# Query and key biases added by VectorE on the way out of PSUM, hi and lo halves made from SBUF by ScalarE and GpSimd

## The chip, the cores and the metric

The program runs on the 8 cores of one Trainium2 chip. Each core computes one element of the batch of 8 from start to end, without a word to the others. The metric is the device time of the slowest core in microseconds (us), the median over runs. "The profiled execution" is one more run, recorded by the hardware profiler; its trace is that of the slowest core, core 3.

## What is computed

Per batch element: x (256 rows of 128) and a context (512 rows of 96). Four blocks follow each other, each of them added to x through a gate:

```python
x = x + tanh(g_xattn[0]) * attention0(layernorm(x), ctx)     # 16 heads of 64, LoRA weights, 4 extra tokens
x = x + tanh(g_ffn[0])   * moe(layernorm(x))                  # 8 experts, the top 2 weighted
x = x + tanh(g_xattn[1]) * attention1(layernorm(x), ctx)      # 8 heads of 16, with biases
x = x + tanh(g_ffn[1])   * nodes(layernorm(x))                # six nodes, below
```

The change is in the last two blocks. Attention1 has `q = x @ Wq + bq`, `k = y @ Wk + bk`. The block of nodes is a chain of six small self-attentions over 256 rows, again 8 heads of 16:

```python
nodes = {-1: inputs}
for c in range(6):
    nsrc = min(c + 1, 5); s = c - nsrc
    q = ew[c, 0] * (nodes[c - 1] @ We[eq] + be[eq])
    k = ew[c, 1] * (nodes[s] @ We[ek] + be[ek])
    v = ew[c, 2] * (nodes[s + nsrc // 2] @ We[ev] + be[ev])
    o = mha(q, k, v, Wq[c], Wk[c], Wv[c], Wo[c])
    nodes[c] = act_w[c] * o + q
```

Node c needs the whole of node c-1 in its queries, so the six can't run beside each other.

## The kernel before

The program is written out by hand: for each engine one function that issues its instructions in order, with semaphores between engines. Attention1 and the six nodes are seven rounds r (r = 0 is attention1, r = c + 1 is node c), each in two steps t of 128 query rows, 14 steps `i = 2r + t` in all. A step is cut into units of scores of 128 x 512: 8 units (one head each) in round 0, where there are 512 keys, and 4 units (two heads each) in the rounds of nodes, where there are 256. What one step has:

- Queries (`queries`, L878). TensorE multiplies the folded weights with the rows, into PSUM bank 6 + t. Ahead of that it writes the bias there with a matmul of its own (L892, in round 0 L890), and the weights' matmul (L900) adds to it.
- The queries' two halves. TensorE takes single-pass operands (fp32r), which lose low bits. So the sum in PSUM is cut in a rounded hi part and the remainder lo. The 128 partitions hold two head groups of 64 rows. For each group a, ScalarE rounds the 64 rows out of PSUM (`q_hi_rows`, L1243), and VectorE writes PSUM minus hi in the other 64 partitions of the same tile `qs` (`q_lo_rows`, L1613; the profile calls the tile `parts`). So one matmul of 128 rows takes hi and lo together. Group a = 0 serves units 0 and 2, group a = 1 units 1 and 3.
- Scores (`r_scores`, L926), which wait for group a of `qs` (semaphore `qs_done`). VectorE takes the row maximum (L1621), ScalarE the exp with its row sum (`r_exp`, L1256). TensorE turns each unit of probabilities (`turn`, L938); VectorE copies the even units out (L1627), ScalarE the odd ones (`copy_odd`, L1262).
- Values and output. TensorE multiplies with the values (L963), VectorE spreads 1/sum (`widen`, L1647 and L1648), TensorE turns that too (L973), VectorE takes it out (`inverse`) and scales (`normalize`, L1660), TensorE multiplies with the output weights (`output`, L983), ScalarE adds the bias and stores the node (`node_out`, L1274).
- Keys of node c >= 1 (`node_keys`, L1001) are made one round ahead at the end of a step with t = 1: two bias matmuls (L1010) and two of the weights (L1012) into bank 4. ScalarE writes `k_low` (half of the partitions rounded, half zero, L1283), VectorE PSUM minus that (`key_mixed`, L1633), and SyncE spreads it with 8 transfers to the padded keys `kpad` (L433). Keys of node 0 (`first_keys`, L987, with bias matmuls at L993) come between round 0 and round 1.

The order on TensorE in one step i of the nodes: turn(i-1, 2); scores(i, 0); turn(i-1, 3); scores(i, 1); values and the turned sums of step i-1; scores(i, 2); output(i-1); turn(i, 0); scores(i, 3); queries(i+1); turn(i, 1); then `node_values` (t = 0) or `node_keys` (t = 1). So the end of each step runs inside the next one, and `queries(i+1)` needs the node rows of step i-1.

The order on ScalarE: copy_odd(i-1, 3), exp 0, exp 1, node_out(i-1), exp 2, the hi halves of i+1, copy_odd(i, 1), exp 3, and with t = 1 `k_low`. GpSimd has nothing to do in the steps.

Of the kernel before, what the change touches and what calls it, by code (L numbers as in the profile page):

```python
# [17 lines left out]
ALU = mybir.AluOpType  # L18
# [125 lines left out]
TAKE_COLUMNS_AT, TAKE_OUT_BIASES_AT = 5, 11  # L144
# [24 lines left out]
def build(nc, T, out):  # L169
    ctx = ExitStack()  # L170
    with ctx:
# [133 lines left out]
        bq_diag = probs[:, 3, 512:768].rearrange("p (g n) -> p g n", g=2)  # L305
# [4 lines left out]
        with ExitStack() as early:  # L310
# [3 lines left out]

        f_v = sb("f_v", [128, NODES])
# [20 lines left out]
            "zeroed values_zeroed kc_pads one_row_done be_scaled bq_diag_done k0_w_done k0_b_done b_lo_done raw_scaled q_full qt_done qs_done r_score r_max_done r_exp_done r_turned copied_even "  # L336
# [3 lines left out]
            "nk_full nk_low_done nk_mixed_done nk_pads nv_full nv_done "  # L340
# [100 lines left out]
        def _(pool):  # L441
# [114 lines left out]
            for t in range(TT):  # L556
                rstd_step(Z["x3_var"], Z["x3_rstd"], t)
            pool.wait_ge(Z["x3_rstd"], TT)
            for t in range(TT):
                rstd_step(Z["last_var"], Z["last_rstd"], t)  # L560

        @block.tensor
        def _(pe):
# [314 lines left out]
            def queries(i):  # L878
                r, t = divmod(i, TT)
                cols = slice(128 * t, 128 * t + 128)  # L880
                if r == 0:
                    pe.wait_ge(Z["bq_diag_done"], 1)
                else:
                    pe.wait_ge(Z["b_lo_done"], 1)
                    pe.wait_ge(Z["one_row_done"], 1)
                    pe.wait_ge(Z["node_done"], i - 1)
                for g in range(2):
                    at = ps[:, 6 + t, 128 * g:128 * g + 128]
                    if r == 0:
# [97 lines left out]
            def first_keys(t):  # L987
# [13 lines left out]
            def node_keys(c):  # L1001
# [5 lines left out]
                else:  # L1007
                    pe.wait_ge(Z["nk_mixed_done"], c - 1)
# [57 lines left out]
            output(1)  # L1066
            queries(2)
# [38 lines left out]
        def _(act):  # L1106
# [196 lines left out]
            node_out(0)  # L1303
            q_hi_rows(2)
            act.wait_ge(Z["zeroed"], 2)
            for t in range(TT):
# [5 lines left out]
                if t == 0:  # L1312
                    node_out(1)
# [4 lines left out]
            key_low(1)  # L1318
            for i in range(TT, STEPS):
# [548 lines left out]
```

## Time and profile before

| what | us |
|---|---|
| median of three runs | 285.88 |
| the three runs | 283.02, 285.88, 288.55 |
| the profiled execution | 283.91 |
| its span on core 3, from the first to the last instruction | 281.8 |
| around the span | 2.1 |
| spans of the 8 cores | 275.1 to 281.8 |

The span has 142 us of attention0 and experts, then some 38 us of attention1 (to about 180 us), then about 100 us of nodes. In the profile a line number is a line of the kernel before; PE is TensorE (PEld its weight loads), ACT ScalarE, DVE VectorE, POOL GpSimd, SP SyncE. PEclk, the granted clock, is a share of full speed.

### The profile page before, as it was taken

The numbers are of one execution on the slowest core, as the hardware profiler recorded it, in microseconds if no ns is written. First come the engines' busy times: TensorE is split into PE (matmuls) and PEld (weight loads), VectorE is DVE, ScalarE is ACT, GpSimd is POOL, SyncE is SP. The second block draws the span as 40 slices with busy tenths as digits, with TensorE's granted clock in tenths as the row PEclk, the third lists the DMA queues.
The fourth block names the chain that finished last, engine by engine and source line by source line (L and its number), as shares of the span: only waits on it lengthen the run. The fifth ranks groups of instructions, "written<-read, shape, count | busy, mean of one in ns | idle before, by whom it ended". The sixth has DMA issues, their size and how long they took to land.

```text
span 281.8 us, 5652 instructions; the slowest of 8 cores (275.1 to 281.8 us)
## 1 busy us (share of the span) xinstructions
PE 248.2 (88%) x1967; PEld 184.4 (65%) x1967; DVE 196.7 (70%) x475; ACT 172.4 (61%) x484; POOL 53.1 (19%) x70
## 2 busy tenths in 40 slices
PE   4896999999999997869995978779989898988974
PEld 1264656666767575869983856566777777766762
DVE  0377678858686647937659885668787869698774
ACT  0334586676563616537438864567888787888770
POOL 1069930440000292065012001000000000000001
PEclk9997999999999999999999999979999999999999
DMA  6993000000027199920000000030030302011000
GB/s 96 264 316 80 0 3 1 2 0 0 2 74 226 40 319 295 296 69 2 0 3 0 2 0 2 1 75 2 2 75 2 77 2 56 22 37 41 2 0 19
DMA packets 7563, 17.67 MB, mean 63 GB/s; under 512 B 1424, under 2 KB 5392, under 8 KB 7152
## 3 DMA queue, kind: packets, MB, share of 16 engines
q1 hardware_dynamic: 7536, 17.31, 22.2%
q8 instruction: 16, 0.26, 0.4%
q14 instruction: 11, 0.09, 0.1%
HBM read 13.51 MB, written 0.13 MB: 48 GB/s over the span
## 4 chain that ended last, share of the span: by engine, by line
PE 65%; DMA 12%; DVE 9%; ACT 7%; issue 5%; SPq 1%; POOL 0%; POOLq 0%; DVEq 0%; ACTq 0%
DMA raw<-in_raw 9%; PE ps L938 7%; PE ps L704 5%; PE ps L721 5%; PE ps L963 5%; PE ps L693 5%; PE ps L926 4%; PE ps L825 4%; ACT pq L1256 3%; PE ps L900 3%; PE ps L806 3%; DMA w_kvc<-in_ctxT 3%; DVE r_nm L1621 2%; PE ps L603 2%; PE ps L618 2%
## 5 line engine op out<-in xcount | busy, mean ns | idle before, releaser
L1256 ACT ACTIVATE pq<-ps,r_nm 128x256 f32<-128x256 f32 (+1 forms) x112 | 55.5, 506 | 4.8 <-DVE r_nm L1621 4.3
L938 PE MATMUL ps<-cst,pq 128*128 128x128 f32 x256 | 39.9, 279 | 10.3 <-ACT pq L1256 9.2
L1621 DVE TENSOR_REDUCE r_nm<-ps 128x2 f32<-128x512 f32 (+1 forms) x64 | 43.5, 685 | 6.9 <-PE ps L926 5.6
L938 PEld LDWEIGHTS ps<-cst,pq 128*128 128x128 f32 x256 | 29.8, 143 | 15.1 <-ACT pq L1256 13.6
L1154 ACT ACTIVATE pq<-ps,nm 128x508 f32<-128x508 f32 x32 | 22.0, 687 | 26.2 <-DVE nm L1449 26.1
L926 PE MATMUL ps<-kpad,parts 128*128 128x256 f32 (+1 forms) x112 | 30.8, 349 | 3.0 <-issue 2.3
L1627 DVE COPY w<-ps 128x512 f32<-128x512 f32 x32 | 21.8, 682 | 7.5 <-PE ps L938 7.3
L1262 ACT COPY w<-ps 128x512 f32<-128x512 f32 x32 | 18.8, 586 | 12.3 <-PE ps L938 11.8
L549 POOL TENSOR_TENSOR rstd<-var_e,cst 128x1 f32<-128x1 f32 x4 | 2.2, 550 | 123.3 <-DVE var_e L1666 123.3
L1256 ACT ACTIVATION_READ_ACCUMULATOR pq<-ps,r_nm 128x1 f32 x112 | 22.8, 204 | 0.0
L704 PE MATMUL ps<-cst,pq 128*128 128x128 f32 x128 | 20.3, 280 | 2.1 <-ACT pq L1154 2.1
L926 PEld LDWEIGHTS ps<-kpad,parts 128*128 128x128 f32 x112 | 17.6, 192 | 6.2 <-issue 5.9
L1449 DVE TENSOR_REDUCE nm<-ps 128x1 f32<-128x508 f32 x32 | 21.6, 675 | 0.0
L721 PE MATMUL ps<-probs,v 128*64 128x256 f32 x128 | 20.2, 402 | 0.0
L704 PEld LDWEIGHTS ps<-cst,pq 128*128 128x128 f32 x128 | 14.6, 144 | 8.0 <-ACT pq L1154 4.0
L1545 DVE SCALAR_TENSOR_TENSOR pq<-w_kvc,ps 128x512 f32<-128x512 f32 x16 | 11.0, 686 | 9.9 <-ACT w_kvc L1228 9.2
L825 PE MATMUL ps<-w,pq 128*128 128x128 f32 x128 | 16.6, 275 | 0.0
L693 PE MATMUL ps<-k_st,q_hi 128*128 128x512 f32 x32 | 15.5, 485 | 0.0
L825 PEld LDWEIGHTS ps<-w,pq 128*128 128x128 f32 x128 | 15.5, 192 | 0.0
L963 PE MATMUL ps<-w,n_v 128*32 128x128 f32 x384 | 15.5, 279 | 0.0
L1243 ACT CAST parts<-ps 64x256 fp32r<-64x256 f32 x28 | 10.3, 366 | 7.9 <-PE ps L900 7.5
L1457 DVE COPY probs<-ps 128x512 f32<-128x512 f32 x16 | 11.0, 687 | 5.8 <-PE ps L704 5.7
(237 smaller groups left out, 505.7 us busy)
## 6 DMA issues: line engine op xcount, KB each, us to landing
raw<-in_raw SPq DMA_DIRECT2D x1, 3840.0 KB, 25.5
kpad<-parts SPq DMA_DIRECT2D x40, 64.0 KB, 2.0
w<-in_w1T SPq DMA_DIRECT2D x1, 2048.0 KB, 9.5
w<-in_w2T SPq DMA_DIRECT2D x1, 2048.0 KB, 10.4
probs<-in_up SPq DMA_DIRECT2D x2, 512.0 KB, 9.5
kpad<-c_k SPq DMA_DIRECT2D x16, 64.0 KB, 6.2
w_qo<-in_w_qo SPq DMA_DIRECT2D x2, 256.0 KB, 8.4
w_qo<-in_w_qo SPq DMA_DIRECT2D x1, 512.0 KB, 11.3
```

The lines of the kernel that those rows point to most:

```text
L693: last = mm(ps[:, w % 2, :], q[:, h, 128 * t:128 * t + 128], k_st[:, h, :], start=(n == 0), stop=(n == 1))
L704: last = pe.transpose(ps[:, 2 + w % 2, 128 * k:128 * k + 128], pq[:, w % 4, 128 * k:128 * k + 128], ident)
L721: last = mm(ps[64 * s:64 * s + 64, bank, 0:N], v0[:, k, 64 * h:64 * h + 64], probs[:, h % 4, N * k:N * k + N], start=(k == 0), stop=(k == ...
L825: last = mm(ps[:, 4 + e % 4, c0:c0 + 128], hs[:, n % 3, h, 128 * t:128 * t + 128], w2T[:, c, :], start=(c % 4 == 0 and t == 0), stop=(c % ...
L926: last = mm(ps[:, score_bank(i, u), nk * n:nk * n + nk], qs[:, a, g, 128 * t:128 * t + 128], all_keys(r, 4 * g + j), start=True, stop=True)
L938: last = pe.transpose(ps[:, 2 + u % 2, 128 * n:128 * n + 128], pq[:, at % 4, 128 * n:128 * n + 128], ident)
L963: last = mm(ps[32 * j:32 * j + 32, 6 + t, 256:384], vals[:, k, 2 * j + half, :], r_probs[:, t, p0:p0 + 128], start=(r == 0 and half == 0 a ...
L1154: a.activation(pq[:, w % 4, 0:SM], ps[:, w % 2, 0:SM], ACT.Exp, bias=nm[:, t, h:h + 1], accum_out=a_sum[:, t, h:h + 1]).then_inc(Z["a_exp" ...
L1256: last = a.activation(pq[:, place % 4, nk * n:nk * n + nk], ps[:, score_bank(i, u), nk * n:nk * n + nk], ACT.Exp, bias=r_nm[:, t, h:h + 1] ...
L1449: v.tensor_reduce(nm[:, t, h:h + 1], ps[:, w % 2, 0:SM], AX.X, ALU.max, negate=True).then_inc(Z["a_max"], 1)
L1621: v.tensor_reduce(r_nm[:, t, 4 * g + at[0]:4 * g + at[-1] + 1], ps[:, score_bank(i, u), :].rearrange("p (n k) -> p n k", n=len(at)), AX.X, ...
L1627: v.tensor_copy(r_probs[:, i % TT, 512 * u:512 * u + 512], ps[:, 2 + u % 2, :]).then_inc(Z["copied_even"], 1)
```

## The change

The biases leave TensorE. VectorE adds them in one instruction as it copies the sum to SBUF (`q_add`, `key_add`, tiles `q_sum` and `k_sum`). ScalarE makes the hi half out of `q_sum`, and GpSimd the lo half (`q_split`). GpSimd makes both tiles of the keys of nodes 1 to 5 as well (`key_split`), in place of ScalarE and VectorE. On ScalarE the hi halves move behind exp 3. In the end of attention1, `widen`, `inverse` and `normalize` of step 0 and `out_biases` stand earlier, and `node_out(1)` stands ahead of the hi halves of step 2. The first keys keep their bias matmuls, but ahead of `queries(2)`.

```diff
-TAKE_COLUMNS_AT, TAKE_OUT_BIASES_AT = 5, 11
+TAKE_COLUMNS_AT, TAKE_OUT_BIASES_AT = 5, 9
...
@@ GpSimd
+            def q_split(i):
+                t = i % TT
+                cols = slice(128 * t, 128 * t + 128)
+                for a in range(2):
+                    rows, other = slice(64 * a, 64 * a + 64), slice(64 * (1 - a), 64 * (1 - a) + 64)
+                    pool.wait_ge(Z["qt_done"], 2 * i + a + 1)
+                    g.tensor_tensor(qs[other, a, :, cols], q_sum[rows, t, :, :], qs[rows, a, :, cols].bitcast(F32),
+                                    ALU.subtract).then_inc(Z["qs_done"], 1)
+                    pool.wait_ge(Z["qs_done"], 2 * i + a + 1)
+
+            def key_split(c):
...
+                g.tensor_scalar(k_low, k_sum, cst[:, C_LOROWS:C_LOROWS + 1], 0.0, ALU.mult, ALU.add).then_inc(Z["nk_low_done"], 1)
+                pool.wait_ge(Z["nk_low_done"], c)
+                g.tensor_tensor(k_mixed, k_sum, k_low.bitcast(F32), ALU.subtract).then_inc(Z["nk_mixed_done"], 1)
...
@@ TensorE
             def queries(i):
...
-                for g in range(2):
-                    at = ps[:, 6 + t, 128 * g:128 * g + 128]
-                    if r == 0:
-                        mm(at, bq_diag[:, g, :], ones[:], start=(g == 0), stop=False, skip_group_check=True)
-                    else:
-                        mm(at, b_parts[:, 0, 128 * g:128 * g + 128], one_row[:, r - 1:r].broadcast_to((64, 128)),
-                           start=(g == 0), stop=False, skip_group_check=True)
...
             def node_keys(c):
...
                 for g in range(2):
-                    mm(ps[:, 4, N * g:N * g + N], b_parts[:, 1, 128 * g:128 * g + 128], one_row[:, c:c + 1].broadcast_to((64, N)),
-                       start=(g == 0), stop=False, skip_group_check=True)
-                    last = mm(ps[:, 4, N * g:N * g + N], f_k[:, c, 128 * g:128 * g + 128], nodes[:, src, :], start=False, stop=True,
-                              skip_group_check=True)
+                    last = mm(ps[:, 4, N * g:N * g + N], f_k[:, c, 128 * g:128 * g + 128], nodes[:, src, :], start=True, stop=True)
...
             output(1)
+            first_bias(0)
+            first_bias(1)
             queries(2)
             first_keys(0)
@@ ScalarE
             def q_hi_rows(i):
...
-                act.wait_ge(Z["q_full"], i + 1)
-                for a_ in range(2):
-                    rows = slice(64 * a_, 64 * a_ + 64)
-                    a.copy(qs[rows, a_, :, 128 * t:128 * t + 128],
-                           ps[rows, 6 + t, 0:256].rearrange("p (g n) -> p g n", g=2)).then_inc(Z["qt_done"], 1)
+                t = i % TT
+                act.wait_ge(Z["q_sum_done"], i + 1)
+                for part in range(2):
+                    rows = slice(64 * part, 64 * part + 64)
+                    a.copy(qs[rows, part, :, 128 * t:128 * t + 128], q_sum[rows, t, :, :]).then_inc(Z["qt_done"], 1)
...
             node_out(0)
+            node_out(1)
             q_hi_rows(2)
...
                 r_exp(i, 2)
+                copy_odd(i, 1)
+                r_exp(i, 3)
                 if i + 1 < STEPS:
                     q_hi_rows(i + 1)
-                copy_odd(i, 1)
-                r_exp(i, 3)
-                if t == 1 and r + 1 < NODES:
-                    key_low(r + 1)
@@ VectorE
+            def q_add(i):
...
+                v.tensor_tensor(q_sum[:, t, :, :], ps[:, 6 + t, 0:256].rearrange("p (g n) -> p g n", g=2),
+                                bias.unsqueeze(2).broadcast_to((128, 2, 128)), ALU.add).then_inc(Z["q_sum_done"], 1)
...
             for s, (i, u) in enumerate(units):
+                if s == len(units) - 6:
+                    widen(0)
                 r_row_max(i, u)
...
+                if s == len(units) - 5:
+                    inverse(0)
                 if s == len(units) - 4:
-                    widen(0)
-                if s == len(units) - 3:
-                    inverse(0)
                     normalize(0)
...
-            key_mixed(1)
...
                 r_row_max(i, 2)
                 if t == 0 and 1 < r < NODES:
-                    key_mixed(r)
+                    key_add(r)
                 r_row_max(i, 3)
                 copy_even(i, 0)
                 if i + 1 < STEPS:
-                    q_lo_rows(i + 1)
+                    q_add(i + 1)
```

ScalarE in the second half of a node step with t = 1, before: exp 2 (two heads), the hi halves out of PSUM, copy_odd 1, exp 3, `k_low`.

```order
L1256 ACTIVATE pq,r_sum<-ps,r_nm 128x256 [waits r_turned,r_max_done]
L1256 ACTIVATE pq,r_sum<-ps,r_nm 128x256
L1243 CAST parts<-ps 64x2x128 [waits q_full]
L1243 CAST parts<-ps 64x2x128
L1262 COPY w<-ps 128x512 [waits r_turned]
L1256 ACTIVATE pq,r_sum<-ps,r_nm 128x256 [waits r_turned,r_max_done]
L1256 ACTIVATE pq,r_sum<-ps,r_nm 128x256
L1283 ACTIVATE parts<-ps,cst 128x512 [waits nk_mixed_done,nk_full]
```

The same place after the change; L1284 is the exp, L1290 copy_odd, L1272 the hi halves, `probs` is where `q_sum` lies.

```order
L1284 ACTIVATE pq,r_sum<-ps,r_nm 128x256 [waits r_turned,r_max_done]
L1284 ACTIVATE pq,r_sum<-ps,r_nm 128x256
L1290 COPY w<-ps 128x512 [waits r_turned]
L1284 ACTIVATE pq,r_sum<-ps,r_nm 128x256 [waits r_turned,r_max_done]
L1284 ACTIVATE pq,r_sum<-ps,r_nm 128x256
L1272 CAST parts<-probs 64x2x128 [waits q_sum_done]
L1272 CAST parts<-probs 64x2x128
```

The hi halves stood ahead of the copy and of exp 3 and now stand behind both, and the instruction for `k_low` is gone.

GpSimd from the end of the experts on, before: the first keys' weights, rstd, the first keys' bias, rstd, and in the nodes nothing until the last rstd.

```order
L541 TENSOR_SCALAR w_kvc<-w_kvc 128x512 [waits fw_done]
L454 TENSOR_TENSOR rstd<-var_e,cst 128x2 [waits ln_var2]
L553 TENSOR_SCALAR c_k<-b_parts 64x512 [waits b_lo_done]
L549 TENSOR_TENSOR rstd<-var_e,cst 128x1 [waits x3_var] x2
L549 TENSOR_TENSOR rstd<-var_e,cst 128x1 [waits last_var,x3_rstd]
L549 TENSOR_TENSOR rstd<-var_e,cst 128x1 [waits last_var]
```

After the change, one round of nodes on GpSimd: L565 and L567 are `key_split`, L554 the lo halves of the two steps behind it.

```order
L565 TENSOR_SCALAR parts<-probs,cst 128x512 [waits nk_pads,nk_sum_done,qs_done]
L567 TENSOR_TENSOR parts<-probs,parts 128x512 [waits nk_low_done]
L554 TENSOR_TENSOR parts<-probs,parts 64x2x128 [waits qt_done,nk_mixed_done]
L554 TENSOR_TENSOR parts<-probs,parts 64x2x128 [waits qt_done,qs_done] x3
L565 TENSOR_SCALAR parts<-probs,cst 128x512 [waits nk_pads,nk_sum_done,qs_done]
```

Per step two instructions of GpSimd stand between ScalarE's hi halves and TensorE's scores, where VectorE had two; once per round the keys' two instructions stand ahead of them.

## Rows read from the trace of the kernel before

**Rows 1.** The page: the chain that ended last, by engine.

```profile
PE 65%; DMA 12%; DVE 9%; ACT 7%; issue 5%; SPq 1%; POOL 0%; POOLq 0%; DVEq 0%; ACTq 0%
```

**Rows 2.** Stretches: length, then busy us of each engine (instructions), PEclk, DMA, GB/s.

```profile
150.00:165.00 15.00, 10.87 (x100) 8.69 (x100) 13.62 (x29) 12.19 (x33) 1.49 (x1) 1.00 0.00 1
182.00:190.00 8.00, 5.67 (x32) 5.03 (x30) 4.87 (x9) 4.74 (x17) 0.00 (x0) 0.79 0.29 66
219.50:235.10 15.60, 14.61 (x147) 11.44 (x146) 12.28 (x28) 12.77 (x43) 0.00 (x0) 1.00 0.15 35
```

**Rows 3.** The timeline of one node step: start, duration, instruction, [idle before <-releaser].

```profile
222.02 0.66 PE L938 MATMUL ps<-cst,pq 128*128 128x128 f32 x4 [0.82 <-ACT pq L1256]
...
222.43 0.48 PE L926 MATMUL ps<-kpad,parts 128*128 128x256 f32 x2
...
222.71 0.59 ACT L1262 COPY w<-ps 128x512 f32<-128x512 f32 x1 [0.74 <-PE ps L938]
...
226.05 0.43 PE L892 MATMUL ps<-raw_rest,b_parts 64*128 64x128 f32 x2
...
226.41 0.71 PE L900 MATMUL ps<-outT,probs 128*128 128x128 f32 x4
...
226.96 0.60 PE L938 MATMUL ps<-cst,pq 128*128 128x128 f32 x4
...
227.94 0.59 ACT L1262 COPY w<-ps 128x512 f32<-128x512 f32 x1
...
228.42 0.48 ACT L1256 ACTIVATE pq<-ps,r_nm 128x256 f32<-128x256 f32 x1
...
229.24 0.21 ACT L1256 ACTIVATION_READ_ACCUMULATOR pq<-ps,r_nm 128x1 f32 x1
...
231.45 0.23 DVE L1648 COPY r_wide<-r_inv 128x128 f32<-128x128 f32 x1
...
231.73 0.14 PEld L973 LDWEIGHTS ps<-cst,r_wide 128*128 128x128 f32 x1 [0.44 <-DVE r_wide L1648]
```

**Rows 4.** Groups by form on GpSimd: count | busy, mean ns | idle before.

```profile
L514 POOL TENSOR_SCALAR a_wide<-a_inv 128x256 f32<-128x256 f32 x8 | 3.2, 404 | 50.2 <-DVE a_inv L1463 50.2
...
L473 POOL TENSOR_TENSOR ctx_parts<-w_kvc,ctx_parts 96x512 fp32r<-96x512 f32 x1 | 1.3, 1280 | 0.1
L472 POOL TENSOR_SCALAR c_k<-w_kvc 96x512 fp32r<-96x512 f32 x2 | 1.2, 614 | 0.2 <-DVE w_kvc L1383 0.2
...
L501 POOL TENSOR_SCALAR xw<-xw 128x256 f32<-128x256 f32 x1 | 0.8, 849 | 0.0
L473 POOL TENSOR_TENSOR x_parts<-xnT,x_parts 128x256 fp32r<-128x256 f32 x1 | 0.7, 722 | 0.1
...
L505 POOL TENSOR_TENSOR xs<-cst,boT 128x256 f32<-128x256 f32 x1 | 0.6, 637 | 0.1
```

**Rows 5.** ScalarE's rounding of 256 columns, from SBUF, by form.

```profile
L1188 ACT CAST parts<-w 128x256 fp32r<-128x256 f32 x14 | 5.5, 409 | 0.9 <-PE ps L773 0.9
```

**Rows 6.** scores(3, 1) and scores(13, 1) on TensorE, timeline.

```profile
191.29 0.48 PE L926 MATMUL ps<-kpad,parts 128*128 128x256 f32 x2
...
268.54 0.49 PE L926 MATMUL ps<-kpad,parts 128*128 128x256 f32 x2
```

**Rows 7.** The end of attention1 and the start of the nodes, timeline.

```profile
161.68 0.50 PE L1052 MATMUL ps<-f_v,raw 128*128 128x1 f32 x4
...
165.44 0.30 PE L973 MATMUL ps<-cst,r_wide 128*128 128x128 f32 x1 [1.86 <-DVE r_wide L1648]
...
177.11 0.69 ACT L1311 ACTIVATE parts<-ps,cst 128x512 fp32r<-128x512 f32 x1 [0.98 <-PE ps L997]
...
186.66 0.69 PE L892 MATMUL ps<-raw_rest,b_parts 64*128 64x128 f32 x2
...
188.29 0.69 PE L938 MATMUL ps<-cst,pq 128*128 128x128 f32 x4
```

**Rows 8.** Transfers of the keys, from the page's DMA issues.

```profile
kpad<-parts SPq DMA_DIRECT2D x40, 64.0 KB, 2.0
```

More of the change, by code:

```diff
@@ L557, in _ @@
                 rstd_step(Z["x3_var"], Z["x3_rstd"], t)
+            pool.wait_ge(Z["k0_b_done"], 1)
             pool.wait_ge(Z["x3_rstd"], TT)
+            q_split(2)
+            key_split(1)
+            for i in range(3, STEPS):
+                r, t = divmod(i - 1, TT)
+                if t == 0 and 1 < r < NODES:
+                    key_split(r)
+                q_split(i)
             for t in range(TT):
@@ L855, in bias_columns @@
                 pe.wait_ge(Z["b_lo_done"], 1)
-                pe.transpose(ps[:, 5, 0:NODES], bv_rows, ident[0:NODES, 0:NODES]).then_inc(Z["fb_full"], 1)
+                pe.wait_ge(Z["one_row_done"], 1)
+                for n in range(2):
+                    for g in range(2):
+                        at = NODES * (2 * n + g)
+                        mm(ps[:, 5, at:at + NODES], b_parts[:, n, 128 * g:128 * g + 128], one_row[:, 0:NODES], start=True, stop=True)
+                pe.transpose(ps[:, 5, 4 * NODES:5 * NODES], bv_rows, ident[0:NODES, 0:NODES]).then_inc(Z["fb_full"], 1)
             pe.wait_ge(Z["in_w1"], 16)
@@ L897, in queries @@
                 else:
+                    pe.wait_ge(Z["node_done"], i - 1)
                     w, src = f_q[:, r - 1, 0:STACK], nodes[:, r - 1, cols]
                 for g in range(2):
-                    last = mm(ps[:, 6 + t, 128 * g:128 * g + 128], w[:, 128 * g:128 * g + 128], src, start=False, stop=True, skip_group_check=True)
+                    last = mm(ps[:, 6 + t, 128 * g:128 * g + 128], w[:, 128 * g:128 * g + 128], src, start=True, stop=True)
                 last.then_inc(Z["q_full"], 1)
@@ L1604, in _ @@
             ln_apply(of_xs, ln_rstd[2], xn_ready[2])
-            def q_lo_rows(i):
+            def q_add(i):
                 r, t = divmod(i, TT)
-                cols = slice(128 * t, 128 * t + 128)
-                for a in range(2):
-                    rows, other = slice(64 * a, 64 * a + 64), slice(64 * (1 - a), 64 * (1 - a) + 64)
-                    dve.wait_ge(Z["qt_done"], 2 * i + a + 1)
-                    v.tensor_tensor(qs[other, a, :, cols], ps[rows, 6 + t, 0:256].rearrange("p (g n) -> p g n", g=2),
-                                    qs[rows, a, :, cols].bitcast(F32), ALU.subtract).then_inc(Z["qs_done"], 1)
+                bias = cst[:, C_XQ:C_XQ + 2] if r == 0 else f_b[:, 0, :, r - 1]
+                dve.wait_ge(Z["q_full"], i + 1)
+                v.tensor_tensor(q_sum[:, t, :, :], ps[:, 6 + t, 0:256].rearrange("p (g n) -> p g n", g=2),
+                                bias.unsqueeze(2).broadcast_to((128, 2, 128)), ALU.add).then_inc(Z["q_sum_done"], 1)
             def r_row_max(i, u):
@@ L1627, in copy_even, with key_add @@
                 v.tensor_copy(r_probs[:, i % TT, 512 * u:512 * u + 512], ps[:, 2 + u % 2, :]).then_inc(Z["copied_even"], 1)
-            def key_mixed(c):
-                dve.wait_ge(Z["nk_low_done"], c)
+            def key_add(c):
+                dve.wait_ge(Z["nk_full"], c)
                 if c >= 2:
-                    dve.wait_ge(Z["nk_pads"], 16 * 8 * (c - 1))
-                v.tensor_tensor(k_mixed, ps[:, 4, :], k_low.bitcast(F32), ALU.subtract).then_inc(Z["nk_mixed_done"], 1)
+                    dve.wait_ge(Z["nk_mixed_done"], c - 1)
+                v.tensor_tensor(k_sum.rearrange("p (g n) -> p g n", g=2), ps[:, 4, :].rearrange("p (g n) -> p g n", g=2),
+                                f_b[:, 1, :, c].unsqueeze(2).broadcast_to((128, 2, N)), ALU.add).then_inc(Z["nk_sum_done"], 1)
             def value_strips(c):
@@ L1703, in out_biases @@
                 v.tensor_scalar(f_rw[:], ones[:], f_r[:, 1, NODES - 1:NODES], None, ALU.mult).then_inc(Z["f_r_done"], 1)
-            q_lo_rows(0)
-            q_lo_rows(1)
+            q_add(0)
+            q_add(1)
             units = [(i, u) for i in range(TT) for u in range(UNITS[0])]
             for s, (i, u) in enumerate(units):
+                if s == len(units) - 6:
+                    widen(0)
                 r_row_max(i, u)
@@ L1730, in _ @@
             x3_norm(1)
-            q_lo_rows(2)
+            q_add(2)
             dve.wait_ge(Z["zeroed"], 2)
@@ L1750, in _ @@
                 r_row_max(i, 1)
-                if i > TT:
+                if i == TT:
+                    key_add(1)
+                else:
                     inverse(i - 1)
```

50 lines of the change are left out of this document (22 added, 28 removed).

## The prediction

> **What bounds the kernel now.** I read the page's chain first, then the stretches, then the timeline of one node step, then GpSimd's groups. The chain that ended last goes through TensorE for 65% of the span and never through GpSimd [rows 1]. In the nodes a round of two steps takes 15.6 us, and TensorE is busy for 14.6 of them at full clock; VectorE and ScalarE have about 3 us free each, GpSimd everything [rows 2]. So the nodes are TensorE's, with two short stalls per round in the timeline: turn(i-1, 3) stood 0.82 us idle for exp 3, and in the other kind of step TensorE's weight load stood 0.44 us idle for `widen` [rows 3]. Everything that TensorE no longer does is worth its time there, provided that what it waits for doesn't come later. That condition is where I think this change fails.
>
> **The stages that the change leaves alone.** The first 142 us (attention0, experts) have the same instructions, but for one small VectorE scaling. I cost them at nothing.
>
> **What TensorE loses.** The two bias matmuls ahead of each node query cost 0.36 us: L892 starts at 226.05, L900 at 226.41 [rows 3]. The bias matmuls of the keys stand behind turn(i, 1) of every other step; what that gives back falls where TensorE is going to wait anyway, as the next part shows.
>
> **The new way of the queries.** Before, ScalarE and VectorE halved the queries while TensorE turned unit 1, and ScalarE did exp 3 afterwards. Now the way runs queries, q_add, and then, since ScalarE has the hi halves behind exp 3, turn(i, 1), copy_odd, exp 3, hi half, lo half on GpSimd, scores(i+1). And scores(i+1, 0) stands ahead of turn(i, 3) on TensorE, so everything behind it waits too: turn(i, 3), the values, the sums, output(i), and with it the next queries. I walk one step round from scores(i, 1), which needs the lo half of group 1.
>
> 1. From the start of scores(i, 1) to the end of turn(i, 1), TensorE's own work: 222.43 to 226.96 + 0.60, or 5.13 us, less the 0.36 of the bias: 4.77 [rows 3]. The other kind of step has the same instructions there, and its stall for `widen` goes, since scores 1 comes later and `widen` doesn't.
> 2. From there to the end of exp 3. ScalarE takes over after 0.03 (turn(i-1, 3) ended at 222.68, its copy began at 222.71), the copy holds it 0.48 (227.94 to 228.42), the two heads of exp 3 take 1.03 (228.42 to 229.24 + 0.21): 1.54 [rows 3].
> 3. The hi half of group 0 out of SBUF: no row has 64 x 256 from SBUF, the nearest is 128 x 256 at 0.41 [rows 5]. A handover is 0.05 (`widen` ended at 231.68, TensorE began at 231.73) [rows 3]. Then GpSimd's half of group 0, its wait on itself of 0.1, its half of group 1, and a handover of 0.05. ScalarE's second half hides behind GpSimd's first.
>
> GpSimd's half is the unknown: no row shows 64 x 256 written into the other 64 partitions. The row of the same operation with the same rounded output and 256 columns is 0.722 us, the one with a plain output 0.637 [rows 4]. GpSimd's shortest row of 256 columns is 0.404 (one input), its longest 0.849 (a scaling), and the same subtraction at 512 columns, the far end, 1.28 [rows 4]. I take 0.72, the nearest row. Then part 3 is 0.41 + 0.05 + 0.72 + 0.1 + 0.72 + 0.05 = 2.05, and a step is 4.77 + 1.54 + 2.05 = 8.36 us. The other way to scores 1, by group 0, then scores 0 (some 0.3, an estimate from its 0.48 of which a part overlaps) and turn 3 (0.41 to the next start [rows 3]), gives 0.41 + 0.05 + 0.72 + 0.05 + 0.3 + 0.41 = 1.94: shorter, so not last.
>
> GpSimd's rows grow from 0.722 at 256 columns to 1.280 at 512, that is 2.18 ns for each column, with a start of 0.16 us ahead of them [rows 4]. The Trainium skill, GPSIMD Engine Reference, section 3.1, puts a two-input element at about 2.6 cycles of 1.2 GHz, or 2.17 ns, and advises VectorE for ordinary elementwise work; by that rule, the trace agrees on the slope. By the columns alone a half would be 0.56, a step 8.09 and the whole 288.4; by the row with its start it is the 291.4 below.
>
> **The sum.** From scores(3, 1) at 191.29 to scores(13, 1) at 268.54 there are ten steps in 77.25 us, 7.73 each [rows 6]. Ten of 8.36 are 83.6: 6.35 more. The way into it: turn(2, 1) ended at 188.29 + 0.69 = 188.98 [rows 7]. Two things move that. The first keys come later: `k_low` stood at 177.11 [rows 7] and now waits for the second bias group, node_out(1) and two hi halves, 1.3 us by my walk; but the row maximum of the first unit no longer waits behind the keys' two instructions, which gives some 0.9 back. And the bias in queries(3), at low clock, took 0.69 [rows 7], of which 0.6 counts. So turn(2, 1) ends at about 188.8, and scores(3, 1) starts at 188.8 + 1.54 + 2.05 = 192.4, 1.1 later than before. Behind scores(13, 1) no query is left and the end is as it was. Together 7.45: the profiled execution of 283.9 becomes 291.4. The median of the runs shown lies 2.0 above the profiled one, and would become 293.3; I forecast 292, between the two and nearer the sum.
>
> **Edits that I cost at nothing.** The keys' split: GpSimd needs 0.61 + 0.1 + 1.28 = 2.0 us behind key_add [rows 4]. ScalarE in that time waits for row maximum 3, and has copy_odd, exp 3 and a hi half (0.48 + 1.03 + 0.41 = 1.92) ahead of it, so GpSimd is free just as the queries' half arrives; without that cover it costs at most what it sticks out, a few tenths in every second step. Its transfers start 2 us later, and each lands 2.0 us after its issue [rows 8]; the keys are used more than a step later. ScalarE's lost `k_low` and VectorE's lost half second lie beside TensorE's waits. In attention1 the earlier `widen` would save TensorE up to 1.86 us [rows 7]. But `out_biases` at unit 9 now waits for the last bias column, which TensorE ended at 162.18 [rows 7]; row maximum 10, exp 10 and turn 10, which stands ahead of the turned sums, follow it, and by my walk the sums start at 165.5 again. Nothing, between -1.9 and +1.
>
> **Rivals.**
> - GpSimd's halves are cheap (not slower by what can be told). At 0.404 the way by group 0 is last, 1.62; a step is 7.93, and the whole 2.05 + 0.67 = 2.7 more: 286.6. At 0.637 it is 5.6 more, 289.5. From 0.64 down this case decides. For it: half the partitions. Against it: the row of 96 partitions and 512 columns fits the line of the one with 128 and 256.
> - The halves are dear: another set of partitions for the output, short inner runs. At 0.849 a step is 8.62 and the whole 294.2; at 1.28, 9.48 and 303.7.
> - The granted clock falls in the steps, as TensorE waits in every one. In the stretch 182 to 190 it was 0.79 after a wait of the first node step, yet in 150 to 165, with TensorE busy 10.9 of 15 us, it held at 1.00 [rows 2]. With 4.77 at 0.79 a step grows by 1.27, and the whole goes to 304.
> - The change does what its form suggests: TensorE's work binds on, the lo halves are there in time. Then 11 biases of 0.36 and 5 stalls of 0.82 go, 8.1 us: 275.8. For that the halves would have to be ready as exp 3 ends, and ScalarE starts them only then.
>
> **How the numbers follow.** My case 0.57, cheap halves 0.24, dear 0.10, clock 0.05, TensorE's work alone 0.04. What a measurement of this kernel can tell from no change is about 2%, 5.7 us. Within it lie the cheap halves and 0.05 of my case: 0.29; slower 0.67; faster 0.04. The range of 286 to 299.5 takes in cheap halves down to 0.4 and dear ones to about 1.0, and the spread of runs.
>
> **What would show it.** Each step right: a round of nodes of 16.7 us in place of 15.6; TensorE idle before scores(i, 0) for over 1 us in every step, released by GpSimd; GpSimd's halves at 0.72 and the hi halves at 0.41 right behind exp 3; GpSimd's keys at 2.0 us and done before the queries' half; the turned sums of step 0 no earlier than before; the granted clock at 1.00 in the nodes. Wrong: rounds of 15.6 or less, or scores that start as soon as TensorE reaches them.

## The result and the profile after

Four runs of the changed kernel took 293.6 to 297.0 us, median 295.5; the kernel before took 284.7 (median of four on the same chip). The ratio is 1.040, with a 95% interval of 1.029 to 1.051: slower. I had forecast 292.0, within 286 to 299.5.

The page after, of core 7: the granted clock in 40 slices, the chain by engine, and two groups (count | busy, mean ns of one | idle before, releaser).

```profile
PEclk9999999999999999899988899789999799979798
...
PE 62%; DMA 12%; ACT 8%; issue 6%; DVE 6%; POOL 3%; SPq 1%; POOLq 0%; DVEq 0%; ACTq 0%
...
L954 PE MATMUL ps<-kpad,parts 128*128 128x256 f32 (+1 forms) x112 | 33.4, 372 | 20.8 <-POOL parts L554 16.0
...
L554 POOL TENSOR_TENSOR parts<-probs,parts 64x256 fp32r<-64x256 f32 x28 | 20.2, 723 | 55.8 <-ACT parts L1272 54.6
```

GpSimd now stands in the chain, which it did not [rows 1], and TensorE's scores wait 16.0 us for its halves (L554). The row PEclk has sevens and eights in the second half.

The timeline of one node step on core 7 (start, duration, instruction, [idle before <-releaser]). L966 is the turn, L1290 copy_odd, L1284 exp 3, L1272 the hi halves, L954 the scores.

```profile
254.77 0.51 PE L954 MATMUL ps<-kpad,parts 128*128 128x256 f32 x2
...
258.81 0.60 PE L966 MATMUL ps<-cst,pq 128*128 128x128 f32 x4
258.83 0.69 POOL L565 TENSOR_SCALAR parts<-probs,cst 128x512 fp32r<-128x512 f32 x1 [4.11 <-issue]
...
259.45 0.59 ACT L1290 COPY w<-ps 128x512 f32<-128x512 f32 x1 [0.33 <-PE ps L966]
259.60 1.27 POOL L567 TENSOR_TENSOR parts<-probs,parts 128x512 fp32r<-128x512 f32 x1
...
259.93 0.49 ACT L1284 ACTIVATE pq<-ps,r_nm 128x256 f32<-128x256 f32 x1
...
260.75 0.21 ACT L1284 ACTIVATION_READ_ACCUMULATOR pq<-ps,r_nm 128x1 f32 x1
260.85 0.82 ACT L1272 CAST parts<-probs 64x256 fp32r<-64x256 f32 x2
...
261.39 1.52 POOL L554 TENSOR_TENSOR parts<-probs,parts 64x256 fp32r<-64x256 f32 x2 [0.51 <-ACT parts L1272]
262.16 0.51 PE L954 MATMUL ps<-kpad,parts 128*128 128x256 f32 x2 [1.52 <-POOL parts L554]
262.50 0.92 PE L966 MATMUL ps<-cst,pq 128*128 128x128 f32 x4
```

The way is the one that was walked: turn(i, 1), copy_odd, exp 3, hi, lo, scores. The keys' split (L565, L567) fits in front of the halves. But the last row took 0.92, where the same turn at 258.81 took 0.60. The stretches around it (length, busy us of PE, PEld, DVE, ACT, POOL with instructions, PEclk, DMA, GB/s):

```profile
255.00:257.00 2.00, 2.00 (x38) 1.36 (x38) 1.45 (x6) 1.98 (x8) 0.00 (x0) 1.00 0.03 8
...
261.00:263.00 2.00, 0.84 (x6) 0.84 (x6) 0.67 (x2) 0.65 (x2) 1.44 (x2) 0.91 0.25 57
263.00:265.00 2.00, 2.00 (x22) 1.57 (x21) 1.43 (x4) 1.52 (x6) 0.00 (x0) 0.50 0.46 106
265.00:267.00 2.00, 2.00 (x28) 1.14 (x21) 0.66 (x3) 1.00 (x5) 0.00 (x0) 0.73 0.44 100
267.00:269.00 2.00, 1.97 (x16) 1.73 (x16) 1.54 (x3) 1.28 (x5) 0.00 (x0) 1.00 0.00 0
```

Behind the wait of 1.52 us the granted clock is 0.50, the level of 1.2 GHz, for over 2 us, and then 1.00 again (2.4 GHz). Such a step takes 9.4 to 9.7 us instead of 8.19. The same happens in attention1, on core 3:

```profile
146.37 1.62 PE L954 MATMUL ps<-kpad,parts 128*128 128x512 f32 x3 [1.42 <-issue]
...
162.48 1.08 PE L966 MATMUL ps<-cst,pq 128*128 128x128 f32 x4 [1.91 <-ACT pq L1284]
```

The table compares stretches in each core's timeline. They run from the start of the first matmul with the weights of queries(i) to the next one named, and "behind 13" from that of queries(13) to the end of TensorE's last matmul. All are medians of the eight cores of the profiled run. "Steps" are the nine from queries(4) to queries(13), 72 on eight cores. "Long" counts those over 0.7 us above the usual one. Where two are given, the first is the step without node keys, the second the one with them.

| kernel | time, us | ratio to before (95%) | queries 0 to 2 | 2 to 4 | one step | long | 4 to 13 | behind 13 |
|---|---|---|---|---|---|---|---|---|
| before | 284.7 | 1 | 27.7 | 20.7 | 7.49, 8.10 | 0 | 69.8 | 12.9 |
| after | 295.5 | 1.040 (1.029 to 1.051) | 30.6 | 20.7 | 8.19 | 13 | 76.5 | 14.1 |
| e1 | 297.5 | 1.047 (1.038 to 1.056) | 29.9 | 19.9 | 8.38, 8.33 | 22 | 79.1 | 14.2 |
| e2 | 285.6 | 1.007 (1.003 to 1.011) | 30.8 | 19.7 | 7.79, 7.73 | 0 | 69.8 | 13.6 |
| e3 | 287.3 | 1.015 (1.008 to 1.022) | 29.6 | 20.3 | 7.78, 7.86 | 3 | 70.3 | 13.6 |
| e4 | 292.6 | 1.035 (1.026 to 1.043) | 29.0 | 20.8 | 8.19 | 16 | 76.5 | 14.1 |
| e5 | 289.3 | 1.018 (1.010 to 1.025) | 30.6 | 20.6 | 8.19 | 0 | 73.7 | 14.1 |
| e6 | 293.7 | 1.032 (1.025 to 1.038) | 29.3 | 19.8 | 7.79, 7.73 | 32 | 78.2 | 13.6 |
| e7 | 276.5 | 0.969 (0.962 to 0.975) | 27.9 | 19.2 | 7.03 | 0 | 63.3 | 12.9 |
| e8 | 286.3 | 1.006 (1.002 to 1.009) | 29.9 | 19.8 | 7.79, 7.73 | 2 | 69.8 | 13.6 |
| e9 | 282.6 | 0.995 (0.990 to 1.000) | 27.8 | 21.6 | 7.49 | 0 | 67.4 | 12.9 |
| e10 | 283.5 | 1.002 (0.998 to 1.006) | 27.5 | 20.9 | 7.66 | 2 | 68.9 | 13.5 |
| e11 | 284.1 | 1.005 (1.001 to 1.009) | 29.3 | 19.8 | 7.79, 7.73 | 2 | 69.8 | 13.6 |

A ratio is taken against the runs of the kernel before on the same chip, whose median was 283.7 to 284.7. Some runs of a kernel are in a second, slower state: the times are medians of all runs, the ratios leave the slow ones out.

### The profile page after: what moved, and what is told of

It reads as the page before. It is cut to its first block, busy times and chain, and to the rows that moved or that the text cites. A ratio compares the mean times of both kernels' runs of the same rounds, so it can differ in the third digit from the quotient of the medians.

```text
span 295.2 us, 5613 instructions; the slowest of 8 cores (285.0 to 295.2 us)
## 1 busy us (share of the span) xinstructions
PE 247.7 (84%) x1929; PEld 185.1 (63%) x1929; DVE 190.3 (64%) x463; ACT 169.2 (57%) x479; POOL 82.5 (28%) x106
## 4 chain that ended last, share of the span: by engine, by line
PE 62%; DMA 12%; ACT 8%; issue 6%; DVE 6%; POOL 3%; SPq 1%; POOLq 0%; DVEq 0%; ACTq 0%
DMA raw<-in_raw 9%; PE ps L966 9%; PE ps L954 8%; PE ps L991 7%; PE ps L756 5%; PE ps L739 5%; ACT pq L1284 4%; PE ps L728 4%; PE ps L860 4%; DMA cst<-in_cst 3%; POOL parts L554 3%; PE ps L841 3%; PE ps L928 2%; ACT parts L1272 2%; PE ps L653 2%
## 5 line engine op out<-in xcount | busy, mean ns | idle before, releaser
L1284 ACT ACTIVATE pq<-ps,r_nm 128x256 f32<-128x256 f32 (+1 forms) x112 | 55.5, 504 | 8.0 <-DVE r_nm L1634 7.6
L954 PE MATMUL ps<-kpad,parts 128*128 128x256 f32 (+1 forms) x112 | 33.4, 372 | 20.8 <-POOL parts L554 16.0
L966 PE MATMUL ps<-cst,pq 128*128 128x128 f32 x256 | 42.7, 294 | 5.4 <-ACT pq L1284 3.1
L966 PEld LDWEIGHTS ps<-cst,pq 128*128 128x128 f32 x256 | 32.2, 151 | 9.5 <-ACT pq L1284 6.4
L954 PEld LDWEIGHTS ps<-kpad,parts 128*128 128x128 f32 x112 | 18.9, 204 | 28.1 <-POOL parts L554 19.3
L554 POOL TENSOR_TENSOR parts<-probs,parts 64x256 fp32r<-64x256 f32 x28 | 20.2, 723 | 55.8 <-ACT parts L1272 54.6
L1290 ACT COPY w<-ps 128x512 f32<-128x512 f32 x32 | 18.7, 586 | 24.2 <-PE ps L966 24.0
L1284 ACT ACTIVATION_READ_ACCUMULATOR pq<-ps,r_nm 128x1 f32 x112 | 22.6, 202 | 0.0
L739 PE MATMUL ps<-cst,pq 128*128 128x128 f32 x128 | 20.1, 279 | 1.8 <-ACT pq L1183 1.8
L1463 DVE TENSOR_REDUCE nm<-ps 128x1 f32<-128x508 f32 x32 | 21.6, 676 | 0.0
L739 PEld LDWEIGHTS ps<-cst,pq 128*128 128x128 f32 x128 | 14.7, 144 | 7.8 <-ACT pq L1183 4.2
L991 PE MATMUL ps<-w,n_v 128*32 128x128 f32 x384 | 17.6, 307 | 0.0
L860 PE MATMUL ps<-w,pq 128*128 128x128 f32 x128 | 17.4, 283 | 0.0
L860 PEld LDWEIGHTS ps<-w,pq 128*128 128x128 f32 x128 | 16.3, 200 | 0.0
L518 POOL TENSOR_SCALAR a_wide<-a_inv 128x256 f32<-128x256 f32 x8 | 3.2, 404 | 46.1 <-DVE a_inv L1477 46.1
## 6 DMA issues: line engine op xcount, KB each, us to landing
w_qo<-in_w_qo SPq DMA_DIRECT2D x1, 512.0 KB, 12.9
```

The source lines that it names most:

```text
L554: g.tensor_tensor(qs[other, a, :, cols], q_sum[rows, t, :, :], qs[rows, a, :, cols].bitcast(F32), ALU.subtract).then_inc(Z["qs_done"], 1)
L739: last = pe.transpose(ps[:, 2 + w % 2, 128 * k:128 * k + 128], pq[:, w % 4, 128 * k:128 * k + 128], ident)
L860: last = mm(ps[:, 4 + e % 4, c0:c0 + 128], hs[:, n % 3, h, 128 * t:128 * t + 128], w2T[:, c, :], start=(c % 4 == 0 and t == 0), stop=(c % ...
L954: last = mm(ps[:, score_bank(i, u), nk * n:nk * n + nk], qs[:, a, g, 128 * t:128 * t + 128], all_keys(r, 4 * g + j), start=True, stop=True)
L966: last = pe.transpose(ps[:, 2 + u % 2, 128 * n:128 * n + 128], pq[:, at % 4, 128 * n:128 * n + 128], ident)
L991: last = mm(ps[32 * j:32 * j + 32, 6 + t, 256:384], vals[:, k, 2 * j + half, :], r_probs[:, t, p0:p0 + 128], start=(r == 0 and half == 0 a ...
```

## The experiments

**e1 and e2: which place in a queue costs.** e1 gives ScalarE's hi halves their place ahead of copy_odd and exp 3 back; e2 also puts VectorE's sum ahead of its copy of unit 0.

```
e1 and e2                      e2 alone
   r_exp(i, 2)                    r_row_max(i, 3)
+  q_hi_rows(i + 1)            +  q_add(i + 1)
   copy_odd(i, 1)                 copy_even(i, 0)
   r_exp(i, 3)                 -  q_add(i + 1)
-  q_hi_rows(i + 1)
```

> The changed kernel with ScalarE's old order: the hi halves ahead of copy_odd and exp 3, VectorE's q_add where it is, behind copy_even 0. The theory of the chain (what lies between turn(i, 1) and scores(i+1) sets the step, and the changed kernel's undisturbed step is 8.19 us) walks it again: q_add ends 1.33 us after turn(i, 1) starts, the hi halves 2.16, copy_odd 2.65, exp 3 3.7, so turn(i, 3) starts at 3.75 where it now starts at about 3.7: a step of 8.1 to 8.2, the time within 1 us of the changed kernel. The rival, that the place of the hi halves behind exp 3 is itself the loss, expects a step of 7.5 and 7 us less. A rival that the granted clock makes the difference expects the same step where the clock is full and fewer or more slow steps.

> As e1_act_order, and q_add ahead of copy_even 0 on VectorE. Chain: q_add ends 0.78 after the start of turn(i, 1), the hi halves 1.6, copy_odd 2.1, exp 3 3.1, and GpSimd's halves run beside exp 3; turn(i, 3) starts at 3.2, a step of 7.6: 10 steps give 6 us back against the changed kernel, 289 or a little less. If the two GpSimd halves themselves were the limit wherever they stand, the step stays above 8.

e1 alone gains nothing, and its steps of 8.38 and 8.33 are longer than expected: the sum comes behind the copy of unit 0, and now copy_odd and exp 3 wait behind the halves that wait for it. With both, every step is 7.73 or 7.79 and no step is long: 10 us are back. The nine steps together take 69.8, as before the change: the steps with keys won (8.10 to 7.73) what the others lost (7.49 to 7.79). What is left of e2's loss lies in attention1 and behind the last query. The timeline of e2:

```profile
221.19 0.41 DVE L1626 TENSOR_TENSOR probs<-ps,f_b 128x256 f32<-128x256 f32 x1
...
221.64 0.83 ACT L1272 CAST parts<-probs 64x256 fp32r<-64x256 f32 x2 [0.50 <-DVE probs L1626]
...
222.49 0.59 ACT L1290 COPY w<-ps 128x512 f32<-128x512 f32 x1
...
223.10 0.47 ACT L1284 ACTIVATE pq<-ps,r_nm 128x256 f32<-128x256 f32 x1
...
223.74 0.50 PE L954 MATMUL ps<-kpad,parts 128*128 128x256 f32 x2 [0.77 <-POOL parts L554]
...
223.92 0.20 ACT L1284 ACTIVATION_READ_ACCUMULATOR pq<-ps,r_nm 128x1 f32 x1
...
224.18 0.66 PE L966 MATMUL ps<-cst,pq 128*128 128x128 f32 x4
```

TensorE stands 0.77 us idle before the scores. But turn 3 needs exp 3, which ended at 224.12 (223.92 + 0.20), so it could hardly have started before 224.18 anyway. The chain is VectorE's sum, then ScalarE's hi halves, copy and exp 3.

**e3 and e8: is GpSimd the price?** e3 is the changed kernel with the lo halves on VectorE, behind its copy of unit 2; e8 has e2's order, attention1 as before, and the lo halves on VectorE behind copy_even(i, 0).

```
-  g.tensor_tensor(qs[other, a, :, cols], q_sum[rows, t, :, :], ...   (GpSimd)
+  v.tensor_tensor(qs[other, a, :, cols], q_sum[rows, t, :, :], ...   (VectorE)
```

> The changed kernel with the lo halves made by VectorE out of the sum in SBUF, behind its copy of unit 2, everything else as changed. Chain: GpSimd's 0.72 becomes about 0.42 per half; then the way by group 0 and turn(i, 3) is last: a step of 7.85 in place of 8.19, 3.4 us less over ten steps, 292. If GpSimd's share doesn't matter (ScalarE's order is all), the step stays 8.19; if GpSimd is the whole loss, it falls to 7.7 or below.

> The same as the one above with three engines rearranged (e6), but every lo half on VectorE, behind its copy_even(i, 0); GpSimd makes only the keys' split. Theory: ScalarE's hi halves, copy and exp 3 end the step, so GpSimd's help with the queries is worth nothing, the steps are 7.7 as in e6 and the time is within 1% of it. Rival (VectorE's queue was full, and the help pays): steps of 7.9 to 8.1 and 2 to 4 us more than e6.

In the order of the change VectorE's halves are worth 0.3 to 0.4 us a step, which was expected, and most of the long steps (3 are left of 13), which was not: the time fell to 287.3 and not to 292. In the better order they are worth nothing: e8 and e11, which differ in this alone, have the same steps and times within each other's spread. The chain of waits of e8, in order of time:

```profile
223.64 0.69 DVE r_nm L1626
224.33 0.34 DVE probs L1608
...
224.72 0.41 issue
225.12 0.41 ACT parts L1254
...
225.55 0.59 ACT w L1272
...
226.16 1.03 ACT pq L1266 x4
...
227.24 0.66 PE ps L948 x4
```

The sum (L1608), both hi halves (0.84, printed as 0.03, 0.41 and 0.41), copy_odd, exp 3, turn 3. Before, the hi halves came straight from PSUM. The sum's 0.41, a handover of 0.04 and the 0.07 that halves from SBUF take longer (0.83 against 0.76) are 0.52; less the bias's 0.36 that is 0.16 of the 0.30 between 7.49 and 7.79, the steps without keys.

**e4: attention1 put back.** Reciprocal, widening, scaling and `out_biases` where they stood.

```
-TAKE_COLUMNS_AT, TAKE_OUT_BIASES_AT = 5, 9
+TAKE_COLUMNS_AT, TAKE_OUT_BIASES_AT = 5, 11
```

> The changed kernel with the rearrangement at the end of attention1 undone: out_biases at unit 11, widen(0) behind unit 12, inverse(0) and normalize(0) behind unit 13. From queries(0) to queries(2) the kernel before takes 27.7 us, the changed one 28.7 to 31.1. If out_biases, waiting at unit 9 for TensorE's last bias column, makes this, TensorE's wait of 1.9 us before turn 10 and the fall of the granted clock behind it go: 28.5 to 29 us, 1 to 2 us off the total. If it is the wait of the first scores for GpSimd's halves, with the fall of the clock at 153 to 157, this stretch keeps its 29 to 31 us. The node steps stay at 8.19.

From queries(0) to queries(2) it takes 29.0 instead of 30.6. The steps are the changed kernel's, the long ones too. So what was moved in attention1 costs 1.6 us together; e4 doesn't part `out_biases` from `widen`, `inverse` and `normalize`.

Most of the 1.6 us is the clock. Core 6 of the changed kernel and core 1 of e4 had 1.00 in the whole stretch, and took 28.7 and 28.4. The timeline of the changed kernel on core 6, and a stretch of it:

```profile
158.49 0.66 PE L966 MATMUL ps<-cst,pq 128*128 128x128 f32 x4 [1.91 <-ACT pq L1284]
...
159.42 1.08 PE L991 MATMUL ps<-w,c_v 128*32 128x128 f32 x32
...
158.00:160.00 2.00, 1.51 (x28) 1.24 (x31) 1.29 (x4) 1.63 (x5) 0.00 (x0) 1.00 0.00 0
```

It is the wait of 1.91 us of core 3, but the turn behind it took 0.66 and not 1.08. Behind this place a low clock followed on six of eight cores after the change and on two in e4, where the wait, now before the turned sums, is 1.87 us. Why the same length of wait had so different an effect stays open.

**e5: does the wait lower the clock?** TensorE gets something to do in its wait.

```
+  pe.wait_ge(Z["q_sum_done"], i + 1)
+  for _ in range(5):
+      mm(ps[:, 6 + t, 384:512], ident, ident, start=True, stop=True)
   (ahead of scores(i, 0))
```

> The changed kernel, with five fp32 128x128 multiplications more on TensorE ahead of each scores(i, 0) from i = 3 on, behind a wait for VectorE's sum of the queries; their results are read by nobody. They fill about 1.1 us of the 1.5 to 1.9 us in which TensorE waits for GpSimd's halves. Theory (the long steps are a lower granted clock, and the clock falls because TensorE stands still there): no step over 9 us is left on any core, all of them are 8.2, the granted clock of the stretch stays at 1.00, and the time falls from 295.5 to about 291 to 293. Rival (the clock falls for another reason): steps of 9.4 to 9.7 stay, as many as in the changed kernel, and the time stays at 295 to 296. If the filling sticks out of the wait, each step is longer than 8.2 by what sticks out.

The timeline of e5 on core 7, and two stretches of the same core:

```profile
253.74 1.28 PE L1109 MATMUL ps<-cst 128*128 128x128 f32 x10
...
255.43 0.50 PE L954 MATMUL ps<-kpad,parts 128*128 128x256 f32 x2 [0.41 <-POOL parts L554]
```

```profile
263.00:265.00 2.00, 1.54 (x12) 1.24 (x10) 0.81 (x3) 0.53 (x2) 1.29 (x2) 1.00 0.00 0
265.00:267.00 2.00, 2.00 (x38) 1.22 (x36) 1.41 (x4) 1.98 (x9) 0.00 (x0) 1.00 0.00 0
```

No step is long on any core, every one is 8.19, and 6.2 us are gone (ratio 1.018 in place of 1.040), although TensorE has more to do. The three long steps of core 7 held 4.0 of them; the other two lie within the spread of the runs (293.6 to 297.0 and 288.1 to 291.8). So the clock in the steps was 4 to 6 us of the 11 that were lost, and it no longer fell once the wait was filled.

**e6 and e11: a place in GpSimd's queue.** e6 is e2 with attention1 put back, the first two steps' lo halves on VectorE, and the keys' split behind the queries' halves; e11 differs from it in one line.

```
(e11)            if t == 0 and 1 < r < NODES:
                     key_split(r)
                 q_split(i)
(e6 has q_split(i) first)
```

> The changed kernel with ScalarE's hi halves ahead of copy_odd and exp 3, VectorE's sum ahead of copy_even(i, 0), the first attention's reciprocal, widening and out biases where they were before the change, and the lo halves of steps 0 and 1 alone on VectorE; GpSimd keeps those of all later steps. Theory (the loss is where the handover chain stands and what was rearranged at the first attention): steps of 7.7, the stretch from queries(0) to queries(2) about 28 instead of 30.6, and a time of about 283, at or just below the kernel before. Rival (the division among three engines costs in itself, by handovers or by the clock): 286 or more, as with the two moves alone.

> As e6 but for one line: on GpSimd the keys' split of a key step stands ahead of the queries' halves of that step again, as in the changed kernel. Theory (in e6 the keys came to GpSimd's queue behind the halves, so their copies into kpad landed too late, and TensorE then stood still and fell to a lower clock): every step is 7.7 to 7.8, and the time 284 to 286. Rival (e6 lost its time to something else of its edits, such as the first attention put back): long steps of 8.6 to 12 stay and the time stays near 294.

e6 missed by 10 us. Its timeline on core 6, GpSimd's keys and what came of them, and a stretch behind the wait:

```profile
203.28 1.28 POOL L567 TENSOR_TENSOR parts<-probs,parts 128x512 fp32r<-128x512 f32 x1
...
204.59 5.07 SPq L437 DMA_DIRECT2D kpad<-parts  x8
...
211.24 0.47 PE L952 MATMUL ps<-kpad,parts 128*128 128x256 f32 x2 [1.85 <-DMA kpad<-parts]
...
213.00:215.00 2.00, 2.00 (x30) 0.98 (x22) 0.71 (x2) 1.61 (x8) 0.00 (x0) 0.50 0.03 8
```

The keys left GpSimd at 204.56 (203.28 + 1.28), and TensorE stood still 1.85 us for their copies more than six microseconds later; the clock of the stretch from 213 to 215 was 0.50. A single transfer lands in about 2 us [rows 8], but SyncE issues the eight one after another, 5.07 us for all or 0.6 each. So the last was issued at about 209.06 and landed at 211.1, just before the scores began. With one line moved back, e11 has steps of 7.7 and 284.1. So late keys, and not the rest of e6, cost its 10 us.

**e7: what was there to gain.** The kernel before without the nodes' bias multiplications.

```
-  mm(at, b_parts[:, 0, ...], one_row[:, r - 1:r]..., start=(g == 0), stop=False, ...)
-  mm(ps[:, 4, N * g:N * g + N], b_parts[:, 1, ...], one_row[:, c:c + 1]..., ...)
```

> The kernel before, with its bias multiplications left out for the nodes' queries and the nodes' keys, so that these biases are missing from the output; nothing replaces them. This is the most that taking them off TensorE could give. Theory: 0.36 us per step comes through whole, and some 0.4 more in each key step, so steps of about 7.2 to 7.4 in place of 7.5 to 8.1, and a time of about 278 to 280. Rival (they lay beside ScalarE's and VectorE's chain and cost nothing): the steps and the time stay as they were, 283 to 285.

This kernel's output lacks these biases. It has steps of 7.03, that is 0.46 and 1.07 less; the queries' bias was 0.36 of the first [rows 3]. A round on core 5:

```profile
204.50:218.60 14.10, 13.05 (x139) 10.58 (x140) 12.28 (x28) 12.52 (x45) 0.00 (x0) 1.00 0.18 40
```

TensorE is busy 13.05 us of 14.10 where it was 14.61 of 15.60 [rows 2]: the idle time is the same, and all that TensorE stopped doing came through.

**e9 and e10: the same bias by another way.** From the kernel before: ScalarE and VectorE take the bias as a per-partition column in the instructions that split the rows out of PSUM anyway. e9 does it for the keys, e10 for keys and queries.

```
-  a.activation(k_low, ps[:, 4, :], ACT.Copy, scale=low_rows)
+  for g in range(2):
+      a.activation(k_low[:, N * g:N * g + N], ps[:, 4, ...], ACT.Identity, bias=f_bl[:, g, c:c + 1], scale=low_rows)
-  v.tensor_tensor(k_mixed, ps[:, 4, :], k_low, ALU.subtract)
+  for g in range(2):
+      v.scalar_tensor_tensor(k_mixed[...], ps[:, 4, ...], f_b[:, 1, g, c:c + 1], k_low[...], ALU.add, ALU.subtract)
```

> The kernel before, with the nodes' key bias alone taken off TensorE, and on another way: ScalarE and VectorE take it as a per-partition column in the instructions that split the keys straight out of PSUM (two of 128x256 each in place of one of 128x512). No sum in SBUF, no third engine, nothing moved; the queries keep their bias multiplication. Theory (the keys' bias has slack around it, so it can leave without putting a wait in its place): the key steps fall from 8.10 to about 7.5 to 7.6, the others stay at 7.49, no long steps, and the time is about 3 us below the kernel before: 281. Rival (the two additional instructions of each engine take the place of what TensorE gives up): 8.0 and 284.

> The same for the nodes' queries also: their hi halves by four instructions of ScalarE of 64x128 with the bias as a column, their lo halves by four of VectorE that add the bias and subtract the hi half, straight out of PSUM. Theory (ahead of scores(i, 0) every instruction counts): TensorE gives up 0.36 us per step, the split grows by 0.4 to 0.8, so steps of 7.6 to 7.9, no faster than with the keys alone: 282 to 286. Rival (the split is hidden, and what TensorE gives up comes through whole, as with the biases left out): steps of 7.1 to 7.2 and 278.

e9's key steps fell from 8.10 to 7.49, all of what was expected. ScalarE's longer part stands behind exp 3 (timeline of e9), where little waits for it:

```profile
206.97 1.03 PE L1017 MATMUL ps<-outT,w_kvc 128*128 128x256 f32 x4
...
208.90 1.03 ACT L1289 ACTIVATE parts<-ps,f_bl,cst 128x256 fp32r<-128x256 f32 x2
```

Nine steps are 2.4 shorter, queries 2 to 4 are 0.9 longer, and the ratio is 0.995 (0.990 to 1.000): under the 2% that count, but the shortest of all kernels here that compute everything. In e10 four instructions for each half take 1.26 us instead of 0.76 and 0.87, and exp 3 is 1.03 late, as its timeline shows, so 7.66:

```profile
220.89 1.26 ACT L1250 ACTIVATE parts<-ps,f_b 64x128 fp32r<-64x128 f32 x4
...
221.65 1.26 DVE L1630 SCALAR_TENSOR_TENSOR parts<-ps,f_b,parts 64x128 fp32r<-64x128 f32 x4
...
223.86 0.66 PE L942 MATMUL ps<-cst,pq 128*128 128x128 f32 x4 [1.03 <-ACT pq L1264]
```

## Why the prediction came out as it did

The time was 3.5 us too low: the step was taken 1.3 too dear over ten, attention1 and the clock too cheap. These errors work against each other, so the forecast lay nearer to the result than its terms did, and that part is luck.

- **The chain of the steps was right.** turn 1, copy_odd, exp 3, hi, lo, scores, and TensorE idle for GpSimd 1.52 us in each step. GpSimd's half was taken at 0.72 and took 0.723; the rivals of cheap and dear halves are out. e2 shows that the queues' order made the loss.
- **The step was sized a little high.** 8.36 forecast, 8.19 measured. Part 1 was 4.64 (254.77 to 258.81 + 0.60), not 4.77, and the first hi half started at 260.85, before exp 3's row sum ended at 260.96. Ten steps were to cost 6.35; undisturbed (e5) they cost 3.9 in nine and 1.2 behind the last query: 5.1.
- **The way in was about right.** It was to cost 1.1. Queries 2 to 4 took the same 20.7, but the first keys' bias (L1020, 1.10 us on core 3, followed 1.0 later by the query) had moved ahead of queries(2), out of this stretch. So 1.0 was lost.
- **Attention1 at nothing was wrong.** It took 2.9 us more. Of them 1.0 is that moved bias, less 0.4 for the bias that queries(2) lost. The step that failed: the walk led from the last bias column to the row maximum and found the sums no later, with every later matmul at full clock. The path held within 0.4 us: where the clock stayed at 1.00 (core 6) the turned sums came 0.4 later, and the whole stretch took 28.7, 1.0 more than the 27.7 before; the moved bias explains most of that. The other 1.9 is the clock. On core 3 the first scores ran at 0.50 behind their wait, and so did turn 10 behind its 1.91 us and the values after it (1.08 and 1.94 us, where such rows take 0.6 to 0.7 and 1.1).
- **The clock had a chance of 0.05, and decided 4 to 6 us in the steps and 1.9 in attention1.** By the medians of the table, 4.7 of the 10.8 us that were lost are the clock (1.9, and 76.5 against e5's 73.7). The prediction's own sign, a clock of 1.00 in the nodes, failed. Its argument was one stretch that held 1.00 with TensorE busy 10.9 of 15 us [rows 2]: a share over a stretch, which says nothing of one wait, and of one core only. As a rival it meant all steps at 0.79; it came as 13 long steps of 72, three of them on core 7; cores 0 and 4 had none, but theirs behind queries(13), where they took 15.5 in place of 14.1. e5 shows that the wait brings it.
- **TensorE's work alone** would have been 275.8: e7, the nearest to it, took 276.5. What was to be gained was sized well, and none of it arrived.

The trace of the kernel before already held the warning, on a core whose rows the prediction doesn't use. The timeline of core 1 at the start of attention1, and the stretch behind the wait:

```profile
149.92 1.11 PE L938 MATMUL ps<-cst,pq 128*128 128x128 f32 x4 [1.91 <-ACT pq L1256]
...
150.00:152.00 2.00, 2.00 (x10) 1.82 (x10) 1.96 (x6) 1.12 (x3) 1.25 (x1) 0.50 0.00 0
```

Core 3 had the same wait and kept 1.00, so a reader of core 3 alone saw nothing. Look at every core before calling a clock safe.

## What to carry to other kernels

Work can leave the engine that binds only by a way that is not longer than the one it had: an addition put between a producer and a split adds a handover and an instruction ahead of everything queued there. Take the addend into an instruction that already reads the data, and only where it has slack behind it (the keys, not the queries; and even e9's gain is too small to be told from no change). After a wait is added ask two things: what stands behind it in each queue, and whether TensorE now stands still long enough for its clock to be at stake.

## What the runs showed of the hardware

- TensorE's granted clock fell to 0.50 behind single waits: 1.42 and 1.91 us in attention1, 1.52 in a node step, 1.85 in e6. Ten dummy matmul instructions in the wait kept it at 1.00 (e5). The wait's length alone doesn't tell: the same 1.5 us left 59 of 72 steps at 8.19, and before the change 1.91 us were followed by 0.50 on core 1 and by 1.00 on core 3.
- Long steps of 72, by the longest wait of the usual step: for 0.82 us (before) none; for 0.77 none in e2 but 2 in e11; for 0.98 (e8) 2; for 1.03 (e10) 2; for 1.23 (e3) 3; for 1.52 there were 13 (after) and 16 (e4); for 1.09 with another of 0.54 (e1) 22.
- Eight transfers of 64 KB issued one after another by SyncE took 5.07 us to issue, and the last landed 6.5 us after the first was issued (e6), where a single one lands in 2.0 [rows 8].
- GpSimd's subtraction of 64 x 256 into the other 64 partitions took 0.723 us, no more than 128 x 256 into the same ones [rows 4].
- Two of ScalarE's roundings of 64 x 256 took 0.83 us from SBUF and 0.76 from PSUM.
